# A Perceiver layer whose latent attention takes its projections in pairs on every second head

## The diff under test

The plan of the stage is rewritten. Heads 1 and 5 of a unit take the key and value projections of the next unit as a pair, heads 3 and 7 its query projection and an output projection of the unit before (in the first and last unit what there is); a pair stands between the head's own transposing jobs and the context of the preceding head. The values of a unit are so projected a unit ahead: VectorE leaves them with their bias in `tmp`, one of two buffers per tile, and a new entry `y` makes their high and low part (ScalarE, then GpSimd) on the unit's first head, when the last context of the preceding unit is done, with semaphores of its own (`vh_done`, `vl_done`). The copies to the score operands (`stack_done`) start behind the query instead of the key projection, and the splitting of the weights of the next group moves to other heads.

```diff
--- before.py
+++ after.py
@@ -76,29 +76,34 @@
 
 
 def l1_plan():
-    plan = [("q", 0, 0), ("k", 0, 0), ("v", 0, 0), ("v", 0, 1), ("q", 0, 1), ("s", 0, 0), ("s", 0, 1), ("k", 0, 1)]
+    plan = [("k", 0, 0), ("q", 0, 0), ("v", 0, 0), ("y", 0, 0), ("v", 0, 1), ("y", 0, 1), ("k", 0, 1), ("s", 0, 0),
+            ("s", 0, 1), ("q", 0, 1)]
     for u in range(UNITS):
+        ahead = u < UNITS - 1
         for h in range(G1):
             nu, nh = u + (h + 2) // G1, (h + 2) % G1
             if nu < UNITS:
                 plan.append(("s", nu, nh))
             plan += [("t", u, 2 * h), ("t", u, 2 * h + 1)]
+            if ahead and h in (1, 5):
+                plan += [("k", u + 1, h // 4), ("v", u + 1, h // 4)]
+            if ahead and h in (3, 7):
+                plan += [("q", u + 1, h // 4)]
+            if u and h in (3, 7):
+                plan += [("o", u - 1, h // 4)]
             if u or h:
                 plan.append(("c", u, h - 1) if h else ("c", u - 1, G1 - 1))
-            if u:
-                plan += {0: [("v", u, 0), ("v", u, 1)], 1: [("x", u - 1, 1)], 4: [("o", u - 1, 0)],
-                         5: [("o", u - 1, 1)]}.get(h, [])
-            if h == 6:
+            if u and not h:
+                plan += [("y", u, 0), ("y", u, 1), ("x", u - 1, 1)]
+            if h == 7:
                 plan.append(("x", u, 0))
-            if u < UNITS - 1 and h in (2, 3, 6, 7):
-                plan.append(("qk"[h in (3, 7)], u + 1, h // 4))
     u = UNITS - 1
     ln = each("L", 0)
     return plan + ln[:2] + [("c", u, G1 - 1)] + [("x", u, 1)] + ln[2:] + [("o", u, 0), ("o", u, 1)]
 
 
 L1_PLAN = l1_plan()
-L1_JOBS = [e for e in L1_PLAN if e[0] not in "sx"]
+L1_JOBS = [e for e in L1_PLAN if e[0] not in "sxy"]
 L1_QK = [e for e in L1_PLAN if e[0] in "qk"]
 
 
@@ -113,7 +118,7 @@
         self.dj = self.dm = self.db = self.dg = 0
 
     def staged(self):
-        return [e for e in self.order if e[0] in "VLv"]
+        return [e for e in self.order if e[0] in "VL"]
 
     def gelus(self):
         return [e for e in self.order if e[0] == "F"]
@@ -154,7 +159,7 @@
     def outputs_after(self, name):
         at = self.order.index(name) + 1
         n = 0
-        while at + n < len(self.order) and self.order[at + n][0] in "OGo":
+        while at + n < len(self.order) and self.order[at + n][0] in "OGov":
             n += 1
         return n
 
@@ -322,6 +327,7 @@
             sem, ("st_done", "ag_done", "sq_done", "ve_done", "rstd_done", "xn_done"))
         bk_hi = sem("bk_hi")
         g_done = sem("g_done")
+        vh_done, vl_done = sem("vh_done"), sem("vl_done")
         ch_done, cl_done = sem("ch_done"), sem("cl_done")
         part_hi = sem("part_hi")
         stack_done, init_done, mask_st = sem("stack_done"), sem("init_done"), sem("mask_st")
@@ -330,6 +336,13 @@
         const_done, id_done = sem("const_done"), sem("id_done")
 
         block = stack.enter_context(nc.Block())
+
+        def v_part(i, lo):
+            tiles = lv[:, 2 * i:2 * i + 2, 0:G1 * 64].rearrange("p t (e n) -> p t e n", n=64)
+            return tiles[:, :, :, 32:64] if lo else tiles[:, :, :, 0:32]
+
+        def v_raw(i):
+            return tmpv[:, i, :, :].rearrange("p t (e n) -> p t e n", n=32)
 
         def alone(eng):
             eng.sem_inc(passed)
@@ -615,7 +628,7 @@
                         pool.wait_ge(row_done, NT * (s.h + 1))
                         alone(pool)
                         phase_load(4)
-                    if kind == "k":
+                    if kind == "q":
                         pool.wait_ge(hi_done, s.job((kind, u, i)) + 1)
                         alone(pool)
                         b = u % HB
@@ -624,25 +637,27 @@
                         pool.dma_start(f32(lk[i][MASK_AT:MASK_AT + 1, :, 0:SEQ]),
                                        f32(mask_row[:, b * SEQ:(b + 1) * SEQ]).unsqueeze(1).broadcast_to([1, 4, SEQ])
                                        ).then_inc(stack_done, 16)
-                    if kind == "v":
-                        vh = lv[:, 2 * i:2 * i + 2, 0:G1 * 64].rearrange("p t (e n) -> p t e n", n=64)
-                        tmp_lo(s.job((kind, u, i)), vh[:, :, :, 0:32], vh[:, :, :, 32:64],
-                               tmpv[:, s.slot((kind, u, i)), :, :].rearrange("p t (e n) -> p t e n", n=32))
+                    if kind == "y":
+                        pool.wait_ge(vh_done, s.h * 2 * UNITS + 2 * u + i + 1)
+                        g.tensor_tensor(v_part(i, True), v_raw(i), f32(v_part(i, False)), ALU.subtract).then_inc(vl_done, 1)
                     if kind == "x":
                         pool.wait_ge(ch_done, s.h * 2 * UNITS + 2 * u + i + 1)
                         g.tensor_tensor(lc[1][:, i, :], csum[:, i, :], f32(lc[0][:, i, :]), ALU.subtract).then_inc(cl_done, 1)
                     if kind == "c":
                         n = s.n + u // HB
-                        if u % HB == 2 and i >= 6:
-                            w_lo_part(WQ, n + 1, i - 6, 2)
+                        if u % HB == 2 and i == 5:
+                            w_lo_part(WK, n + 1, 0, 2)
+                            w_lo_part(WK, n + 1, 1, 2)
+                        if u % HB == 2 and i in (6, 7):
+                            w_lo_part(WV, n + 1, i - 6, 2)
                         if u % HB == 3 and i in (0, 1):
-                            w_lo_part(WK, n + 1, i, 2)
-                        if u % HB == 3 and i in (3, 4):
-                            w_lo_part(WV, n + 1, i - 3, 2)
+                            w_lo_part(WQ, n + 1, i, 2)
                         if (u, i) in ((0, 1), (0, 2)):
                             w_lo_part(WO, n, i - 1, 2)
-                        if (u, i) in ((HB, 5), (HB, 6)):
-                            w_lo_part(WO, n, i - 5, 2)
+                        if (u, i) == (HB, 7):
+                            w_lo_part(WO, n, 0, 2)
+                        if (u, i) == (HB + 1, 0):
+                            w_lo_part(WO, n, 1, 2)
                     if (kind, u, i) == ("c", UNITS - 1, 3):
                         rstd_of(0, s.h * LN_HALF + 6, EPS_RMS)
                     if kind == "L":
@@ -868,6 +883,8 @@
                         continue
                     if kind == "x":
                         act.wait_ge(ring_free, s.job(("c", u, 4 * i + 3)) + 5)
+                        if u and i == 0:
+                            act.wait_ge(ring_full, s.job(("o", u - 1, 1)) + 1)
                         a_.activation(lc[0][:, i, :], csum[:, i, :], ACT.Copy).then_inc(ch_done, 1)
                         continue
                     if kind in "qk":
@@ -880,10 +897,11 @@
                             if f < 3:
                                 ins.then_inc(part_hi, 1)
                         ins.then_inc(hi_done, 1 + s.outputs_after(e))
-                    if kind == "v":
-                        vh = lv[:, 2 * i:2 * i + 2, 0:G1 * 64].rearrange("p t (e n) -> p t e n", n=64)
-                        hi_of_tmp(s, None, e, vh[:, :, :, 0:32],
-                                  tmpv[:, s.slot(e), :, :].rearrange("p t (e n) -> p t e n", n=32))
+                    if kind == "y":
+                        if u:
+                            act.wait_ge(ring_full, s.job(("c", u - 1, G1 - 1)) + 1)
+                        act.wait_ge(ring_free, s.job(("v", u, i)) + 5)
+                        a_.activation(v_part(i, False), v_raw(i), ACT.Copy).then_inc(vh_done, 1)
                     if kind == "t":
                         hd, half = divmod(i, 2)
                         if half == 0 and (u, hd) != (UNITS - 1, G1 - 1):
@@ -895,17 +913,17 @@
                         if (u, i) == (0, 1):
                             act.wait_ge(ring_free, s.begin() + 4)
                             split_hi(WO, n)
-                        if (u, i) == (HB, 5):
+                        if (u, i) == (HB, 7):
                             act.wait_ge(ring_free, s.job(("o", HB - 1, 1)) + 5)
                             split_hi(WO, n)
+                        if u % HB == 2 and i == 5:
+                            split_hi(WK, n + 1)
                         if u % HB == 2 and i == 6:
+                            act.wait_ge(ring_free, s.job(("q", u + 1, 1)) + 5)
+                            copy_pa(n + 1)
+                            split_hi(WV, n + 1)
+                        if u % HB == 2 and i == 7:
                             split_hi(WQ, n + 1)
-                        if u % HB == 2 and i == 7:
-                            act.wait_ge(ring_free, s.job(("k", u + 1, 1)) + 5)
-                            copy_pa(n + 1)
-                            split_hi(WK, n + 1)
-                        if u % HB == 3 and i == 2:
-                            split_hi(WV, n + 1)
                     if kind == "L":
                         hi_of_tmp(s, None, e, hT[0][:, i, pair(0)], tmp[:, s.slot(e), :])
 
@@ -1250,7 +1268,7 @@
                         nmax(s.score(head), head % 4, head % 2, KEYS1, SCALE1)
```

(18 more changed lines are left out.)

## The program it belongs to

```python
def _L1_xattn_ref(x, latents, attention_mask, q_w, q_b, kv_w, kv_b, out_w, out_b, ...):
    residual = latents
    h = jnp.concatenate([x, latents], axis=1)             # 256 + 256 tokens per batch
    q = (latents @ q_w + q_b).reshape(b, k_len, NH, DH)   # 16 heads of width 32
    kv = (h @ kv_w + kv_b).reshape(b, p + k_len, NH, DH, 2)
    kmat, v = (kv[..., 0], kv[..., 1])
    attn = jnp.einsum('bkhd,bnhd->bhkn', q, kmat) / DH
    attn = jnp.where(full_mask[:, None, None, :], attn, -jnp.inf)
    attn = jax.nn.softmax(attn.astype(jnp.float32), axis=-1).astype(q.dtype)
    attn_out = jnp.einsum('bhkn,bnhd->bkhd', attn, v).reshape(b, k_len, H)
    attn_out = attn_out @ out_w + out_b + residual
    ...
```

## Where the time went without the edit

| | before |
|---|---|
| median of 3 runs | 3494.61 us (3494.49 to 3494.88) |
| the profiled execution | 3496.54 us, span 3494.7 us |
| PE busy | 3303.2 us, 95% |
| DVE busy | 2065.7 us, 59% |
| ACT busy | 1705.9 us, 49% |
| POOL busy | 1389.3 us, 40% |
| granted TensorE clock | 0.991 of full |
| contexts of the first half's latent attention (line 1606) | from 1229.8 to 1564.5 us |

### One profiled run, no edit

How to read it: one execution, slowest core, us unless ns; L and a number is a source line. 1 busy time by engine, 2 the same in 40 slices (tenths; PEclk the granted TensorE clock), 3 DMA queues, 4 the chain that set the end, 5 groups by cost and what they waited for, 6 DMA issues and landing times.

```text
span 3494.7 us, 55546 instructions
## 1 busy us (share of the span) xinstructions
PE 3303.2 (95%) x19648; PEld 2882.8 (82%) x19648; DVE 2065.7 (59%) x3568; ACT 1705.9 (49%) x3681; POOL 1389.3 (40%) x1495
## 2 busy tenths in 40 slices
PE   7999999999999988889999999999999999888899
PEld 6888888888878877777878888888888787777777
DVE  5555566555563388884265555665555624888832
ACT  3444444444443388773344444444444434787632
POOL 5333344333342255453153434444343423554521
PEclk9999999999999999999999999999999999999999
DMA  3111111111111211112221101111110122111111
GB/s 108 50 33 48 33 48 31 43 39 34 47 34 58 78 30 41 25 34 85 78 77 33 49 27 45 36 37 48 33 48 28 40 63 70 28 41 25 45 59 39
DMA packets 66910, 161.70 MB, mean 46 GB/s; under 512 B 22417, under 2 KB 22545, under 8 KB 65745
## 3 DMA queue, kind: packets, MB, share of 16 engines
q1 hardware_dynamic: 59136, 135.77, 12.7%
q0 software_dynamic: 7632, 24.06, 2.8%
HBM read 138.68 MB, written 8.39 MB: 42 GB/s over the span
## 4 chain that ended last, share of the span: by engine, by line
PE 78%; DVE 12%; ACT 5%; POOL 2%; issue 2%; DMA 0%; ACTq 0%; SPq 0%; DVEq 0%; POOLq 0%
PE ring L1338 68%; PE ring L1358 5%; PE scores L1338 4%; DVE arena L1262 4%; ACT probs L705 2%; DVE nms L973 2%; DVE nm L971 2%; PE ring L1606 1%; ACT arena L879 1%; POOL hT_lo L474 1%; DVE arena L938 1%; POOL probs L490 1%; DVE res L967 1%; DVE tmp L962 1%; DVE tmp L951 0%
## 5 line engine op out<-in xcount | busy, mean ns | idle before, releaser
L1338 PE MATMUL ring<-w_hi,arena 128*128 128x512 f32 x2176 | 737.9, 398 | 33.0 <-DVE arena L1262 19.8
L457 POOL TENSOR_TENSOR w_lo<-w_raw,w_hi 128x1024 fp32r<-128x1024 f32 (+1 forms) x224 | 507.2, 2269 | 356.0 <-ACT w_hi L683 355.7
L474 POOL TENSOR_TENSOR arena<-tmp,arena 128x512 fp32r<-128x512 f32 x160 | 209.8, 1311 | 898.5 <-ACT arena L700 898.5
L490 POOL TENSOR_SCALAR probs<-probs,rc 128x256 f32<-128x256 f32 (+1 forms) x768 | 412.3, 552 | 364.2 <-DVE rc L977 363.7
L705 ACT ACTIVATE probs<-scores,nms 128x257 f32<-128x257 f32 (+1 forms) x768 | 411.5, 541 | 255.5 <-DVE nms L973 250.1
L1338 PEld LDWEIGHTS ring<-w_hi,arena 128*128 128x128 f32 x2176 | 412.3, 189 | 124.1 <-issue 28.1
L1338 PE MATMUL ring<-hT_hi,w_hi 128*128 128x512 f32 (+1 forms) x1280 | 473.8, 370 | 7.0 <-POOL hT_lo L474 3.4
L1338 PE MATMUL ring<-hT_hi,w_lo 128*128 128x512 f32 (+1 forms) x1280 | 471.9, 369 | 0.0
L1338 PE MATMUL ring<-hT_lo,w_hi 128*128 128x512 f32 (+1 forms) x1280 | 471.7, 369 | 0.0
L1338 PE MATMUL ring<-w_lo,arena 128*128 128x512 f32 x1088 | 430.1, 395 | 0.0
L967 DVE TENSOR_TENSOR res<-ring,res 128x512 f32<-128x512 f32 x416 | 285.2, 686 | 226.4 <-PE ring L1338 219.0
(11 more groups left out here) (97 smaller groups left out, 6407.5 us busy)
## 6 DMA issues: line engine op xcount, KB each, us to landing
w_raw<-wsets SPq DMA_DIRECT2D x208, 512.0 KB, 3.6
vr_raw<-vrows SPq DMA_DIRECT2D x52, 256.0 KB, 3.8
arena<-arena POOLq DMA_DIRECT2D x32, 256.0 KB, 3.1
res<-x SPq DMA_DIRECT2D x16, 256.0 KB, 3.6
latents<-res POOLq DMA_DIRECT2D x4, 1024.0 KB, 4.8
arena<-arena POOLq DMA_DIRECT2D x32, 128.0 KB, 2.2
res<-latents POOLq DMA_DIRECT2D x4, 1024.0 KB, 6.1
out<-res SPq DMA_DIRECT2D x16, 256.0 KB, 2.0
```

The costliest lines, as they stand in the source:

```text
L457: ins = g.tensor_tensor(W[1][:, lo:lo + width], w_raw[:, lo:lo + width], f32(W[0][:, lo:lo + width]), ALU.subtract)
L474: g.tensor_tensor(dst_lo, src, f32(dst_hi), ALU.subtract).then_inc(tmp_done, 1)
L490: ins = g.tensor_scalar(dst[:, q, :], dst[:, q, :], rc[:, j, q:q + 1], 1.0, ALU.mult, ALU.mult)
L1338: ins = t_.matmul(dst, lhs[a], rhs[b], start=(k == 0), stop=(k == n - 1))
```

## A guess before measuring

In latent attention no engine was taken as full, time being lost where engines wait for each other. Per half 31 us removed and 17 returned left 14, 28 us in both, giving 3467 us, range 3442 to 3495.

## Measured

The kernel now needs 0.6% more time.

The changed kernel takes 3515.14 us in the median (3513.32 to 3519.97), the kernel before 3494.74 us in the same series; the ratio is 1.006 (95% interval 1.0042 to 1.0077). It is slower by about 20 us, and so outside the predicted range.

The account below looks back on a forecast made before the run.

Parts of the forecast that it names:

- TensorE's waits for the projections' low parts and for the values go: Latent attention stage: TensorE's waits of 24.7 us (key/query low parts) and 10.2 us (values) lose 31 of 35 us per half.
- The wait for the probabilities grows from 7.4 to about 25 us: Latent attention: exponentials queue behind pair and context on ScalarE, so TensorE waits longer for probabilities; 17 us returned per half.
- No matmul or copy is added: Latent attention stage: the changed plan only reorders work, adding no matmul or copy; no time was put on it.
- The rival: Latent attention, heads without a pair: 1 us lost at each of 56 pair-fed heads beyond the 17, about 3523 us; slower 0.12.
- VectorE's idle time as a ceiling: Latent attention stage: VectorE's 44 idle us of 310 limit the gain, far above the 14 us predicted per half.

## Review

### Why the prediction was wrong

The main cause of the slowdown is TensorE's clock in the latent attention stage, where it falls to its lower level at pauses that the new order makes. The same 2213 matmuls kept TensorE busy 11.3 us longer in the first half and 6.2 us longer in the second, at a granted clock of 0.93 and 0.95 instead of 0.98, while its idle time stayed at 61 us per half; the stage grew by 10.9 and 6.8 us, 17.7 of the 18.8 us by which the profiled spans differ. That it is the clock, and that pauses make it fall, was shown by filling them: eight transposes that nobody reads, run ahead of the wait for the probabilities on every odd head, brought the clock back to 0.99 and the stage from 375 and 372 to 362 us, below the 364 and 365 us of before, although TensorE had 256 matmuls more per half; the whole kernel took 3491.65 us, 0.9974 of before (0.9954 to 0.9993). The same transposes behind the wait left the clock at 0.96 and 0.95 and the stage at 398 and 400 us. The kernel before shows the same tie between its own runs: 3489.98 us at a mean clock of 0.993, 3515.29 us at 0.986.

Step by step:

- *TensorE's waits for the projections' low parts and for the values go: 31 of 35 us per half.* Right. In a stretch of 310 us of the first half the first fell from 24.7 to 0.9 us, the second from 10.2 to 1.7; of 35 us, 32 went. A wait of 5.4 us for the addition that drains a context, which was not counted, went too.
- *The wait for the probabilities grows from 7.4 to about 25 us.* This step failed in its size. The wait grew to 39.8 us, from 6.0 in the same stretch (the 7.4 us were read over 5 us more), so 34 us came back where 17 had been put in the sum. With that TensorE's idle time, from which the forecast took 14 us per half, is unchanged: 60.5 and 62.5 us against 60.9 and 61.9. The estimate had no term for how little TensorE has to do between the end of a pair (two projections, one behind the other) and the transposes that need the next probabilities: two contexts, the scores of two heads and one head's transposes.
- *No matmul or copy is added.* The count is right, 2213 matmuls in the stage of either kernel. But the sum had no term for TensorE's busy time, which rose by 11.3 and 6.2 us because the clock fell, and this turned a null into a loss. In the first half the lower level held for 51.0 us of the stage, against 14.0 us before, in the second for 38.0 against 13.5.
- *The rival, heads without a pair that run at the latency of maximum, exponentials and normalisation, with 3523 us.* It came nearest to the time and named the heads; one pause per two heads is what the trace shows (33 in the first half, mostly of 1.3 to 1.7 us). That its number lay near was in part luck, as it had no clock in it and the pauses by themselves did not make the kernel slower: where the clock stood at the full level, a unit of eight heads took 42.6 to 42.7 us in the changed kernel and 43.5 to 43.9 before. What lies above the time of before is the clock.
- *VectorE's idle time as a ceiling far above the gain.* It was not reached, and how near it is stays open. When the exponentials were put ahead of pair and context, the wait for the probabilities fell from 46.4 to 24.9 us in the stage of the first half, and waits for VectorE's low parts came to 18.9 us. A unit at the full clock went from 42.6 and 42.7 to between 41.1 and 43.2 us, with VectorE busy for some 37 to 39 of them, stalls included.

The Trainium skill, page "TensorE: Matmul & The Clock Gate", section "HAM oscillation — how this bites in real kernels", describes a kernel whose bursts of matmuls are shorter than the waits for transfers between them, so that the clock falls in the wait and the next burst starts at the lower rate. This trace agrees in part: of the eight falls in the first half five came while TensorE waited and three 0.3 to 0.6 us after it had gone on, as behind a pause of 1.73 us, after which a key projection's matmuls started every 0.21 instead of every 0.12 us. Here the waits are for another engine's results, and most bursts, some 8 to 13 us, are longer than the waits.

The place of the pair, between a head's transposes and the context of the head before, is not the fault: with the pairs moved behind that context the kernel took 3605.6 us (1.0301 of before), and with the pauses filled there as well 3551.3 us, against 3491.65 us with the pauses filled and the pairs in their place.

What stays open is which pause costs the clock. Before, TensorE waited as long in all and in pauses of like length (1.45 to 1.66 us in front of projections and contexts) and spent 14.0 us at the lower level; after, not every pause of 1.73 us is followed by a fall: the one ending at 1433.9 us is, the ones ending at 1302.3 and 1344.9 us are not. The runs show that filling the pauses ends most of the falls (10.5 us at the lower level are left in each half), not what the chip weighs.

### What to carry to other kernels

Before bunching TensorE's long jobs, look at what the stretches between the bunches hold: a pause that moves from between projections into a stretch of short jobs can cost the same idle time and a lower clock on top. After a reordering compare busy time at equal instruction counts with the granted clock beside it; if idle time is unchanged, busy time has grown and the granted clock has fallen, the clock is the first suspect. Unread matmuls in a wait that is there anyway are a cheap test for it, with the same matmuls behind the wait as the control.

### What the runs showed of the hardware

- In the first half the granted clock of the changed kernel fell eight times: once after waits of 4.03 and 1.06 us close together, and seven times at or just behind single waits of 1.36 to 2.40 us. The stage, with the same number of instructions on every engine and the same idle time of TensorE, became 10.9 us longer.
- A VectorE instruction on 128 x 2 numbers lasted as long as GpSimd kept going beside it, and it looks held up by it; no run took the GpSimd work away. The scaled maximum takes 0.17 us as a rule; per stage it took 16.3 us in all before, 20.7 us in the changed kernel and 37.0 us with the exponentials ahead, where two of 64 lasted 6.9 us, each beside seven back-to-back GpSimd instructions:

```profile
L993 DVE TENSOR_SCALAR nms<-nm 128x2 f32<-128x2 f32 x64 | 37.0, 578 | 2.2
```

  It is counted as busy time, so VectorE's 333.5 busy us in that run are not 333.5 us of work. The Trainium skill, page "SBUF — State Buffer", section "Who interferes with whom", has VectorE and GpSimd share a pair of ports that one of them holds alone, and lists this kind of instruction among those that can need it. The trace agrees, and shows the stall, 6.92 us, outlasting a single GpSimd instruction, of which the longest beside it takes 1.3 us.
